# An earlier first product at two stage starts, and an earlier copy of the last scatter indices, in a graph network kernel

**Trace summary.** The page is one execution under the profiler, slowest core; times in us unless marked ns, Lnnn a source line. Parts: engine busy times, 40 slices in busy tenths (PEclk is TensorE's granted clock), DMA queues, the critical chain, the costliest instruction groups (busy, mean ns, idle before and its releaser), DMA issues.

```text
span 1926.5 us, 26364 instructions
## 1 busy us (share of the span) xinstructions
PE 1716.5 (89%) x5204; PEld 790.3 (41%) x5204; DVE 1432.0 (74%) x3470; ACT 1086.6 (56%) x1769; POOL 1354.1 (70%) x1180
## 2 busy tenths in 40 slices
PE   7889999999999999999759898989798889889787
PEld 3334444444444444444335353534343434444321
DVE  2168888888888888887386878878687868788854
ACT  2179999999999999999313333333333333333322
POOL 2068888888888888886147577777676777677775
PEclk9989999999999999999879999989898989899899
DMA  8378898888888888887359799999998999899997
GB/s 304 125 199 198 200 215 181 168 169 168 169 169 169 169 170 168 169 170 147 55 220 407 287 400 371 393 358 409 354 401 305 391 376 393 316 388 353 382 403 308
DMA packets 176171, 515.11 MB, mean 267 GB/s; under 512 B 22112, under 2 KB 33247, under 8 KB 176065
## 3 DMA queue, kind: packets, MB, share of 16 engines
q0 software_dynamic: 144992, 473.51, 79.1%
q1 hardware_dynamic: 28656, 36.13, 5.5%
q10 hardware_dynamic: 2416, 4.46, 0.6%
HBM read 453.77 MB, written 60.23 MB: 267 GB/s over the span
## 4 chain that ended last, share of the span: by engine, by line
PE 52%; DVE 15%; issue 13%; ACT 8%; DMA 4%; POOL 2%; DVEq 0%; ACTq 0%; POOLq 0%; SPq 0%
PE bank L969 18%; PE bank L1209 16%; ACT wide L1096 5%; PE bank L1202 5%; PE bank L871 5%; PE bank L921 4%; DMA wide<-in_w_du,w 3%; DVE wide L1125 3%; PE bank L1186 3%; DVE wide L1164 3%; POOL wide L564 2%; PE bank L931 2%; DVE wide L847 1%; ACT wide L1107 1%; DVE w L784 1%
## 5 line engine op out<-in xcount | busy, mean ns | idle before, releaser
L564 POOL DMA_INDIRECT wide<-in_w_du,w x620 | 659.6, 1064 | 295.1 <-issue 146.3
L969 PE MATMUL bank<-wide 128*128 128x512 f32 x1240 | 601.0, 630 | 113.7 <-ACT wide L664 110.3
L1209 PE MATMUL bank<-w,wide 128*128 128x512 f32 x1344 | 613.4, 599 | 0.0
L847 DVE SCALAR_TENSOR_TENSOR wide<-wide,w 128x512 f32<-128x512 f32 x620 | 435.8, 749 | 97.8 <-DMA wide<-in_w_du,w 87.9
L664 ACT ACTIVATE wide<-ident,w 128x128 f32<-128x128 f32 x640 | 237.4, 399 | 463.2 <-DVE wide L847 456.0
L969 PEld LDWEIGHTS bank<-wide 128*128 128x128 f32 x1240 | 235.2, 199 | 439.7 <-issue 219.5
L1209 PEld LDWEIGHTS bank<-w,wide 128*128 128x128 f32 x1344 | 242.3, 190 | 303.4 <-issue 303.2
L1067 POOL DMA_INDIRECT agg_d<-wide x168 | 287.2, 1709 | 67.1 <-issue 25.6
L1053 POOL DMA_INDIRECT wide<-P_d,wide x168 | 199.9, 1190 | 113.7 <-DVE wide L1139 63.2
L1164 DVE SCALAR_TENSOR_TENSOR wide<-wide 128x1024 f32<-128x1024 f32 (+1 forms) x172 | 206.6, 1201 | 62.1 <-ACT wide L1096 61.7
L1093 ACT ACTIVATE wide<-wide 128x1024 f32<-128x1024 f32 (+1 forms) x172 | 177.2, 1030 | 79.4 <-DVE wide L1125 72.9
(11 more groups left out here) (108 smaller groups left out, 1387.2 us busy)
## 6 DMA issues: line engine op xcount, KB each, us to landing
wide<-in_w_du,w POOLq DMA_INDIRECT x620, 6.8
agg_d<-wide POOLq DMA_DIRECT2D x22, 256.0 KB, 10.6
wide<-in_ea_t SPq DMA_DIRECT2D x84, 64.0 KB, 3.4
wide<-in_x SPq DMA_DIRECT2D x20, 256.0 KB, 6.8
wide<-agg_d SPq DMA_DIRECT2D x20, 256.0 KB, 7.3
wide<-P_d,wide POOLq DMA_INDIRECT x168, 4.4
wide<-Q_d,wide POOLq DMA_INDIRECT x168, 4.0
agg_d<-wide POOLq DMA_INDIRECT x168, 5.1
```

Source lines behind the costliest of these rows:

```text
L564: pool.indirect_dma_start(out=ring[k], out_offset=None, in_=w_du, in_offset=bass.IndirectOffsetOnAxis(ap=idx[:, s, j:j + 1], axis=0), boun ...
L847: dve.scalar_tensor_tensor(junk[:, j % 2, :], ring[j % RING][:, 0:D], prob[:, s, h, k:k + 1], xc[:, s, :], ALU.mult, ALU.mult, accum_out=i ...
L969: pe.matmul(banks[s][0:R, :], dg[:, j % DSLOTS, 0:R], ring[j % RING][:, D:2 * D], start=(j == 0), stop=(j == PICKS - 1)).then_inc(f_pe, 1)
L1209: last = pe.matmul(Wb[t % 2][0:R, :], hT[:, t % 2, k, 0:R], w2[:, k, :], start=(k == 0), stop=(k == KC - 1))
```

**Starting point.**

| what | value |
|---|---|
| time, median of 3 (lowest to highest) | 1928.33 us (1926.46 to 1930.11) |
| the profiled execution: its own time, and its span | 1928.47 us, 1926.5 us |
| TensorE busy, 23 to 95 us from the span's start | 65.48 of 72 us |
| TensorE's last product of stage 1 ends | about 88.5 us |
| the two parts of W1, issue to landing | 5.5 us and 9.1 us (issued at 1.30 and 2.30 us) |
| a scatter into the sums, issue to landing, median | 5.1 us |
| VectorE ends the message of edge tile 164 | 915.42 us (914.73 + 0.69) |
| granted clock, 937.5:939.8, 939.8:945.8, 945.8:950.4 us | 0.82, 0.50, 1.00 |

**Computes.**

```python
edge_feat = concat([x[src], x[dst], edge_attr])        # x is normalised here
h = mish(edge_feat @ W1 + b1)
messages = mish(h @ W2 + b2)
agg = segment_sum(messages, dst)
u = mish(concat([x, agg]) @ W3 + b3)
y = x + u @ W4 + b4
gnn = layernorm(y) * gamma + beta
# ffn: 8 heads; queries x @ Wq against two sets of 256 keys, top 8 of each, top 8 of the 64 sums,
# softmax; 64 rows of w_down and of w_up per node:
inner = einsum('bd,bhkd->bhk', x, w_down[indices])
out = einsum('bhk,bhkd->bd', relu(inner) * softmax(scores), w_up[indices])
```

**Change tried.** In stage 1, the transposes of tile 1 move from ahead of tile 0's products to between the two halves (m = 0 and m = 1) of tile 0's products. In stage 3, the first node tile's products with the lower half of W3 move ahead of the second tile's transposes. In stage 2, the destinations of edge tiles 164 to 167 are copied into `six` at steps 171 and 173 instead of 172 and 174; the waits on earlier scatters ahead of the copy stay.

```diff
                 turn(0)
                 for t in range(NT):
-                    if t + 1 < NT:
+                    if 0 < t < NT - 1:
                         turn(t + 1)
...
                     for m in range(2):
                         if t == 0:
+                            if m:
+                                turn(1)
                             pe.wait_ge(c_w1[m], 16)
                         for k in range(KC):
...
+        SOON = ET - 4
         LAG = 4
...
                 node_T(0, first)
+                node_w3(0, first)
                 node_T(1, second)
-                node_w3(0, first)
                 node_w3(1, second)
...
-                        if c % 2 == 0 and in_range(c - 8, i):
+                        back = 7 if static(i) and c - 7 >= SOON else 8
+                        if c % 2 == back % 2 and in_range(c - back, i) and not (back == 8 and c - 8 >= SOON):
 
-                            t, k = c - 8, (c - 8) % 4
+                            t, k = c - back, (c - back) % 4
                             for r in range(2):
                                 need(dve, e_sc[r], 16 * (t // 2 - 1 + 2 * i))
```

**Outcome.** Change in run time: -0.16%.

The kernel with the change took 1923.37 us (median of 12 runs, 1921.27 to 1926.66), and the kernel before, run beside it, 1926.63 us (12 runs). The ratio is 0.9984, with a 95% interval of 0.9977 to 0.9992: faster by 0.16%, about 3.1 us.

A forecast was written before the change was run, and what follows sets the result against it. Each engine's order was taken to set the time where a pipeline starts or drains, with TensorE bounding stage 1. Gains of 2.9 + 0.9 + 2.0 = 5.8 us gave 1922.5 us, range 1918.5 to 1927.0 us.

The forecast's parts named there:

- start-up: Stage 1: half of tile 0's products fill TensorE's wait for tile 1's rows; 2.9 us gained, passing whole.
- Earlier index copy: End of stage 2: tile 164's scatter waits for 162's scatter, not its copy, and goes at about 919.3 us; 0.9 us gained.
- Node order: Start of stage 3: 1.8 us earlier start plus 1.5 us of clock, less 1.3 us back; net 2.0 us gained.
- The 1.8 us of earlier start: Start of stage 3: the first tile's products could begin at 938.9 us rather than 940.72 us; 1.8 us gained.
- 1.3 us for VectorE's wait: Stage 3: ScalarE's second-tile copies go first and VectorE's last mish step waits for second-tile products; 1.3 us back.
- The 1.5 us of clock: Stage 3: half the clock's slow stretch, 2.5 us, may go as TensorE idles less before it; counted as 1.5 us.
- The way to end slower: Early gains absorbed in edge pipeline and waits, second node tile costs 1.3 us: 1929.6 us; slower by over 0.2%, chance 0.05.

**Why the prediction came out as it did.**

The forecast was 1922.5 us, with faster by more than 0.2% as the likeliest case. The measured 1923.37 us lie within the range of 1918.5 to 1927.0 us, but that range also holds the kernel before. The gain is 0.16%, only 3.1 us of the 5.8 us forecast, and when the changed kernel was timed again, at 1925.11 us, it was not clear of noise (ratio 0.9996, 0.9986 to 1.0007). That the time came within 0.9 us of the forecast is luck: the 5.8 us were taken from 1928.33 us, a median of three runs, while the kernel before took 1926.63 us beside the changed one. Two of the three terms held and one did not. **The main cause of the measured gain is the start-up:** with the transposes of x tile 1 moved between the halves of tile 0's products, and nothing else changed, the kernel took 1923.71 us beside 1926.53 us, a ratio of 0.9986 (0.9978 to 0.9995).

- **Start-up: 2.9 us forecast, 2.8 us measured.** TensorE waited 3.45 us for tile 1's rows while tile 0's work was ready, and from 23 us to its last product of the stage at about 88.5 us it was busy throughout (65.48 us), so what it gains there reaches the end. With this move alone the edge stage began 2.0 us earlier, and the sums were loaded 1.8 us earlier. The size hangs on the records at half clock: the first eight (half of tile 0's products) took from 5.58 to 6.58 us in two executions of the changed kernel, and the edge stage began 2.76 us and 1.66 us earlier than in the trace of before. The Trainium skill, TensorE: Matmul & The Clock Gate, section "What's actually happening", says that the number of slow products at a kernel's start varies from run to run; the two executions agree.
- **Earlier index copy: 0.9 us forecast, about 1.2 us in the traces.** The mechanism was right: the scatter of tile 164 is released by the landing of that of 162, and no longer by the copy. It goes 5.61 us behind that scatter and not 6.89 us, so this step gave 1.3 us where the forecast had 0.9 us. From tile 162's scatter to the loads of the sums six of seven traces with the copy took 18.55 to 18.88 us and three without it 20.04 to 20.11 us. In the seventh, at 19.91 us, a late landing left hardly any of it. The copy was not timed alone; with the start-up move and the copy, and the node order of before, the kernel took 1920.91 and 1922.78 us in two sets of runs, 2.8 and 0.9 us less than with the start-up move alone.
- **Node order: 2.0 us gained forecast; no run shows a gain.** This is the step that failed. The products of the first node tile ahead of the second tile's transposes (the new order), and nothing else, gave 1927.35 us (ratio 1.0001, 0.9991 to 1.0010). With the other two parts kept and the old order put back, the kernel took 1920.91 and 1922.78 us (0.9972 and 0.9989); the whole change took 1923.37 and 1925.11 us (0.9984 and 0.9996).
  - *The 1.8 us of earlier start, less 1.3 us for VectorE's wait, was counted as a gain of 0.5 us.* The products did start 1.8 us earlier, but the wait took back all of it. The first tile's last mish step stands behind the second tile's addition on VectorE, so the first tile goes on only when both tiles' products are done. In the old order TensorE idles 1.59 us for the second sum, in the new one 0.69 us twice, for the copy of each tile's transposes. With the clock held up by fillers (products in TensorE's gaps whose results nothing reads), from the first tile's first to its second transposes takes 11.34 us in the new order and 11.08 us in the old one. With the mish put ahead of that addition, and no fillers, it takes 10.04 us, and the kernel 1921.06 us. The Trainium skill, TensorE: Matmul & The Clock Gate, section "Architectural detail: the array is 16× 32×32, not 1× 128×128", calls ScalarE and VectorE strict first-in-first-out queues; the 1.35 us of the changed kernel from 942.34 us, when the mish was ready, to 943.69 us, when VectorE multiplied it in, are that rule at work here.
  - *The 1.5 us of clock were counted as gained.* The clock did stay up in the first tile's products of the changed kernel's first trace, but then fell in its products with W4: 5.40 us instead of 3.70 us. Three traces of the new order had one, one and two such groups; four of the old one had their slow part in the sixteen records of both tiles' products (8.55 to 9.57 us instead of 7.03 us). So the slow clock moved and did not go. The mean granted clock over the whole span, which is on record for every execution, agrees: 0.9615 over the 24 executions of the changed kernel and 0.9613 over the 18 with only its node order put back. One filler product in each gap left no slow group in either order's trace; the mean clock was 0.9632 over 22 executions, and the time 1921.51 us in the new order and 1920.90 us in the old.
- **The way to end slower** was that the early gains are absorbed in the edge pipeline while the node order costs 1.3 us. The early gains were not absorbed, and a cost of that size is not shown.

What stays open is whether the new order loses time. From the first transposes to the first gather the traces show it at 43.3, 43.3 and 45.0 us and the old one at 42.4, 43.1, 43.1 and 44.5 us: 0.6 us apart in the mean. The timed medians, with the other two parts kept, are about 2 us apart; but the same kernel, timed twice, differed by 1.7 us in the new order and by 1.9 us in the old. Where such a loss would come from is not shown either: at full clock the order itself accounts for 0.26 us in the traces, and the mean granted clock shows no more slow time in the new order.

**What to carry to other kernels.**

Moving work forward into a wait pays where the engine that waited bounds all of the stage behind it, and there it can be counted from the timeline: here 2.8 us of a wait of 3.45 us. Where two tiles share engines that execute in order, look first at the order on every engine behind the moved work: the first tile gained nothing here, as one engine made it wait for the second, and the earlier start merely cut one gap into two. A gain that is read from a slow clock should not be counted when the new order has gaps of its own, as the clock may fall there. And a forecast is best taken from a median of many runs: three runs of the kernel before put it 1.7 us above the median of twelve.

**What the runs showed of the hardware.**

- The stretch from the first feed-forward gather to the end, with the same instructions in all kernels, took between 940.4 and 945.6 us in the ten traces (the kernels before and after and eight more). That spread is larger than any part of this change, so single executions cannot rank the variants.
- The granted clock is given as 1.00 for 10.7 to 16.1 us of the trace of the changed kernel, although the first eight records of products there took 5.58 us and the next eight 3.60 us. The length of the records, not that column, told the clock at the start.
- The same chain of scatters at the end of the edge stage, with the same data, once took at least 1.0 us longer than in six other traces (19.91 us against 18.55 to 18.88 us).
- The timed value of an execution was 1.9 to 4.5 us longer than its span on the core, so some of the spread of the times lies outside what a trace shows.
